# The lag table's load: third in SyncE's queue, or first on ScalarE's queue

## The diff under test

The load of the lags leaves SyncE's queue, where it was the third of 22 loads, and becomes ScalarE's first instruction, ahead of the load of its function table. Semaphore, source, destination and size stay as they are.

```diff
--- before.py
+++ after.py
@@ -315,7 +315,6 @@
 
             sp.dma_start(pk[:, 0:PK_FIRST], pack[:, 0:PK_FIRST]).then_inc(s_x, 16)
             sp.dma_start(kbd[:, 0:KB_FIRST], kbd_in[:, 0:KB_FIRST]).then_inc(s_kbd, 16)
-            sp.dma_start(lags, toe_in).then_inc(s_toe, 16)
             sp.dma_start(kbd[:, KB_FIRST:], kbd_in[:, KB_FIRST:]).then_inc(s_kbd2, 16)
             load_ternary(0, 0)
             load_ternary(0, 1)
@@ -384,6 +383,7 @@
 
         @block.scalar
         def _(act):
+            nc.scalar.dma_start(lags, toe_in).then_inc(s_toe, 16)
             nc.scalar.preload_act_table_set("silu_and_others")
             act.wait_ge(vT_done, 1)
             nc.scalar.copy(vbd[:, 0:KB_FIRST], ps[:, V0_BANK, 0:KB_FIRST]).then_inc(v_ready, 1)
```

## The computation

```python
# k = v = ctx (128 x 256: 16 groups of 8 channels, 256 positions), q = layernorm(x)
kv = jnp.einsum('bhil,bhjl->bijhl', k_, v_)
y = irfft(rfft(kv, n=2 * L) * rfft(ssm_kernel, n=2 * L))[..., :L]   # causal convolution along L
out = y + kv * D[None, None, None, :, None]
out = jnp.einsum('bijhl,bhil->bjhl', out, q_)
x = x + tanh(g_xattn[0]) * out
x = x + tanh(g_ffn[0]) * ternary_ffn(layernorm(x))      # silu(h w1q) * (h w3q) @ w2q
x = x + tanh(g_xattn[1]) * cross_attention(layernorm(x), ctx)
x = x + tanh(g_ffn[1]) * moe(layernorm(x))              # 16 experts, top 4, and a shared one
```

## Where the time went without the edit

| what | before |
|---|---|
| time, median of 3 (lowest to highest) | 86.39 us (85.78 to 86.58) |
| the profiled execution, its own time | 86.09 us |
| span of its slowest core (core 5) | 84.3 us |
| spans of the 8 cores | 82.1 to 84.3 us |
| TensorE busy | 75.8 us, 90% of the span |
| VectorE busy / ScalarE busy / GpSimd busy | 37.4 / 33.8 / 10.8 us |
| moved by DMA on core 5 | 13.93 MB |
| the lags' load in the chain that ended last | 8% of the span |

### Profiler output for the unedited kernel

One profiled execution on the slowest core, in us unless ns is written; L12 is line 12 of the kernel. 1 busy time (PEld: TensorE's weight loads), 2 busy tenths in 40 slices (PEclk: granted clock), 3 DMA queues, 4 the chain that ended last, 5 costly groups with the idle time before them and its releaser, 6 DMA issues.

```text
span 84.3 us, 1472 instructions; the slowest of 8 cores (82.1 to 84.3 us)
## 1 busy us (share of the span) xinstructions
PE 75.8 (90%) x567; PEld 60.7 (72%) x567; DVE 37.4 (44%) x102; ACT 33.8 (40%) x76; POOL 10.8 (13%) x28
## 2 busy tenths in 40 slices
PE   4899199999999869986899999999999999999970
PEld 4787099489899769964558966676868676779840
DVE  0310778598847977330147657332224041323020
ACT  6020047700692774436883134416064242535400
POOL 7020700443444500000000200000000000000000
PEclk9999999999999999999999999999999999999999
DMA  1968999999999999999995100000000000000001
GB/s 26 202 172 269 320 266 297 352 336 317 350 339 326 343 343 321 335 325 359 347 324 222 46 0 0 0 0 0 0 0 0 8 0 0 0 0 0 0 0 62
DMA packets 3318, 13.93 MB, mean 165 GB/s; under 512 B 496, under 2 KB 880, under 8 KB 2544
## 3 DMA queue, kind: packets, MB, share of 16 engines
q1 hardware_dynamic: 3312, 13.84, 51.5%
HBM read 13.71 MB, written 0.13 MB: 164 GB/s over the span
## 4 chain that ended last, share of the span: by engine, by line
PE 74%; DMA 8%; DVE 6%; ACT 4%; issue 3%; SPq 1%; POOL 1%
PE ps L938 24%; PE ps L964 12%; DMA lags<-in_lags 8%; PE ps L734 6%; PE ps L757 5%; PE ps L815 4%; PE ps L869 3%; PE ps L954 3%; PE ps L748 3%; PE ps L773 2%; ACT pexp L460 2%; PE ps L837 2%; PE ps L883 2%; PE ps L767 2%; PE ps L740 2%
## 5 line engine op out<-in xcount | busy, mean ns | idle before, releaser
L938 PE MATMUL ps<-wpair,xr 128*128 128x352 f32 x64 | 20.2, 461 | 0.0
L938 PEld LDWEIGHTS ps<-wpair,xr 128*128 128x128 f32 x64 | 11.6, 190 | 5.3
L734 PE MATMUL ps<-ones 128*128 128x128 f32 x78 | 12.8, 316 | 1.1 <-DVE ones L563 1.1
L734 PEld LDWEIGHTS ps<-ones 128*128 128x128 f32 x78 | 11.7, 228 | 1.3 <-DVE ones L563 1.1
L964 PE MATMUL ps<-wpair,gt 128*128 128x256 f32 x44 | 10.8, 379 | 0.0
L964 PEld LDWEIGHTS ps<-wpair,gt 128*128 128x128 f32 x44 | 8.2, 190 | 2.0
L691 DVE TENSOR_TENSOR pr<-ps,s 128x352 f32<-128x352 f32 x8 | 4.2, 524 | 10.5 <-PE ps L938 10.5
L482 ACT ACTIVATE sg<-pr,rs3sq 128x352 f32<-128x352 f32 x8 | 4.7, 590 | 8.1 <-DVE pr L691 8.1
L540 DVE TENSOR_TENSOR weighed_s<-ps,lags 128x1024 f32<-128x1024 f32 (+7 forms) x8 | 5.5, 749 | 4.7 <-POOL lags L367 3.9
L701 DVE TENSOR_TENSOR gg<-sg,prob 128x352 f32<-128x352 f32 x8 | 4.2, 525 | 7.1 <-ACT sg L482 6.9
L393 ACT ACTIVATE tern<-wf 128x682 fp32r<-128x682 f32 (+1 forms) x6 | 4.8, 802 | 6.3 <-DMA wf<-in_w 6.3
(11 more groups left out here) (142 smaller groups left out, 100.3 us busy)
## 6 DMA issues: line engine op xcount, KB each, us to landing
wpair<-in_pairs SPq DMA_DIRECT2D x6, 1088.0 KB, 24.3
wpair<-in_pairs SPq DMA_DIRECT2D x2, 960.0 KB, 19.8
wf<-in_w SPq DMA_DIRECT2D x4, 341.0 KB, 9.7
wf<-in_w SPq DMA_DIRECT2D x2, 384.0 KB, 12.3
ctxp<-in_wkv SPq DMA_DIRECT2D x1, 640.0 KB, 10.8
wshared<-in_shared SPq DMA_DIRECT2D x1, 608.0 KB, 32.2
lags<-in_lags SPq DMA_DIRECT2D x1, 576.0 KB, 6.8
kbd<-in_apart SPq DMA_DIRECT2D x1, 320.0 KB, 7.8
```

Source lines behind the costliest of these rows:

```text
L734: nc.tensor.matmul(ps[:, bank, 0:cols].rearrange("p (r n) -> p r n", n=P), ones, ones.unsqueeze(1).broadcast_to([P, cols // P, P]), start= ...
L938: last = nc.tensor.matmul(hbank(c, w)[:, 0:HE if c == SHARED else C2], a, b, start=n == 0, stop=n == len(terms[w]) - 1)
```

## On the chip

Slower: a run takes 4.0% more time than it did.

| | before | after |
|---|---|---|
| time, median of 4 runs each (lowest to highest) | 86.09 us (85.41 to 86.58) | 89.55 us (88.72 to 89.80) |
| ratio after / before, 95% interval | | 1.0405 (1.0342 to 1.0467) |
| the profiled execution, its own time | 86.09 us | 89.62 us |
| span of the slowest core | 84.3 us (core 5) | 87.8 us (core 7) |
| mean of the 8 spans | 83.0 us | 86.4 us |

A forecast was written before the change was run, and what follows sets the result against it. The prediction took the slowest core's first attention to wait for the lags; the gain was the smaller of 1.3 us (weighing) and about 0.9 us (w1), so 86.4 - 0.9 = 85.5 us, range 84.6 to 86.5.

The forecast's parts named there:

- the lags ended the wait of the first attention: Start of the slowest core: lags land, GpSimd adds the diagonal, and VectorE starts weighing the scores at 9.01 us.
- a load issued 0.9 us earlier lands earlier: Load of the lags: issued at about 0.7 us beside the load of x instead of 1.64 us, so weighing starts earlier.
- sharing would cost the load of x 1.2 us: Load of x, landed by 3.23 us before: sharing the transfer engines with the lags, it lands 1.2 us later.
- the scores would start at 7.2 us: TensorE's first attention scores, at 6.00 us before: they start at 7.2 us because x lands 1.2 us later.
- the first batch's scores take 0.5 us: First attention on TensorE: about 0.5 us, estimated from 24 products' 2.62 us, so weighing starts near 7.7 us, 1.3 us earlier.
- the gain is capped by the second half of w1: ScalarE waits for this ternary weight until 12.88 us, its sum precedes the gather at 14.95 us; gain limited to about 0.9 us.
- the hole in the transfers: Transfer engines, 3.85 to 4.95 us, 75 and 8 GB/s against about 300 later: filled, it gives back up to 0.95 us.
- behind the gather a change should reach the end: After the gather TensorE and VectorE hardly wait for loads, so the gain of about 0.9 us should reach the kernel's end.
- The way to slower: Start: lags crowd out x and values until about 6 us, TensorE's clock falls, about 87.3 us; chance 0.09 of over 1% slower.

## Afterwards

### Why the prediction was wrong

The main cause of the loss: the 576 KB of lags went into the transfer engines together with x and the first values, which the first attention needs before it needs the lags. On the mean core x was used 3.0 us later (6.4 us instead of 3.4) and the first values were transposed 3.5 us later (8.3 instead of 4.8), and the first attention started weighing its scores 2.5 us later. VectorE's ternary steps of w1 follow the weighing and stand ahead of x1 (x after the first attention), so x1 came 2.1 us later and the up-projection's product with the second part of x1 2.0 us later. The other 1.3 us are the up-projection at a lower granted clock.

With the lags issued first in SyncE's queue and none in ScalarE's, x was as late (6.6 us) and the kernel took 89.26 us, 1.0312 times the kernel before. With the lags on ScalarE's queue but issued at 2.15 us x was back at 3.5 us, so it was the sharing that had made it late. That run's time, 1.0144 times the kernel before instead of 1.0405, is no proof of what the early x is worth: the lags then came late, the weighing started only 0.35 us earlier than in the changed kernel, and most of what came back was the up-projection at full clock (2.8 us instead of 4.1). No run had both x and the lags as early as the kernel before with the lags on a second queue.

- That the lags ended the wait of the first attention, and that a load issued 0.9 us earlier lands earlier: right. They landed at 6.8 us instead of 8.4 on the mean core. It bought nothing, as they were no longer what was waited for.
- That sharing would cost the load of x 1.2 us: this is the step that failed. It cost 3.0 us. The prediction put the number down without working it out, though it noted that the lags have rows three times as long. The engines gave the two queues equal packets, not equal bytes: 53 of the lags and 50 of SyncE's queue in one microsecond, with 0.24 MB against 0.08 MB. With the lags cut into three loads of shorter row pieces the bytes came out even and x was used at 4.25 us, 0.8 us later than before, which is the size of cost that the prediction had assumed (1.2 us).
- That the scores would start at 7.2 us, 1.2 us later: this timed x alone, although the first values were named as sharing too. They are the second load of SyncE's queue, behind x, inherited all of x's delay, and TensorE transposes them ahead of the scores; scoring began at 10.64 us on the slowest core.
- That the first batch's scores take 0.5 us, estimated from 2.62 us for the 24 products of two batches: too little. Its third of them would be 0.87 us, and from the first score to the first weighing the changed kernel took 1.4 us on the slowest core (10.64 to 12.02 us).
- That the gain is capped by the second half of w1, whose sum stands ahead of the gather, and that w1 would come up to 0.95 us earlier as the hole in the transfers is filled: w1 did come earlier, at 11.5 us instead of 12.0 on the mean core. But it was not the cap that it was taken for. On the slowest core of the kernel before ScalarE had done w1's sum and waited 0.30 us more, for TensorE's transposes of the other values; these set the gather's start there. TensorE waited for w1's sum on two cores of eight only (0 and 3, 0.77 and 0.63 us). The row of the slowest core:

```profile
14.14 0.59 ACT L401 COPY vbd<-ps 128x512 f32<-128x512 f32 x1 [0.30 <-PE ps L740]
```

- That behind the gather a change should reach the end: the 2.0 us did, and no step behind the up-projection took any of it back (3.3 us at its last product, 3.4 us at the end). The 1.3 us that the lower clock adds on the way were no term of the forecast; a lower clock stood only in its way to slower.
- The way to slower was named, with its mechanism (long rows crowd out x and the values until 6 us, and TensorE's clock falls), and given 9% and 87.3 us. It was what happened, 2.2 us worse. The clock's part is shown: with TensorE's waits filled by products on a constant the up-projection took 2.75 us instead of 4.1, and the kernel 88.22 us, 1.0171 times the kernel before instead of 1.0405. That the waits alone bring the clock down is not: one core of the changed kernel and one of the kernel before waited as long at full clock.

The profile before could have moved the odds. The load of x is 192 KB and landed in 2.5 us, the lags 576 KB and in 6.8 us; whoever lets both start at 0.7 us has 768 KB ahead of the last packet of x if the engines share in the worst way, and at the 196 to 288 GB/s that the slices of the profile before show from 2.2 to 3.85 us, 768 KB take 2.7 to 4.0 us from 1.65 us on. By this estimate x would land between 4.4 and 5.7 us; it was used at 6.4 us. That way deserved more than a side remark.

The Trainium skill, DMA: Bandwidth & Descriptors, says under "Issuing engines are not separate DMA queues" that transfers started by ScalarE and SyncE run on the same 16 engines and interleave, and that a second issuing engine saves only the time to issue; under "Queues, rings and completion order" that each engine goes round its queues by packets. The traces agree that the queues interleave, and by packets: 53 to 50. The issue came 0.9 us earlier, and x was used 3.0 us later.

### What to carry to other kernels

An early load on a second queue isn't free: here it took its turns from what was in flight, and with its larger packets it took three quarters of the bytes. Before moving a load up, add its bytes to every load that will be in flight with it, and ask which of those is needed first; here x was used 5 us before the lags (3.4 and 8.4 us on the mean core). A queue is also an order of priority: of the orders tried here, the one queue in which the loads stand as they are used was the fastest. No run put a small load on the second queue, so what that costs stays open. And ask what stands between the work that is sped up and the next thing that needs it: here it was VectorE's work on w1, not the gather.

### What the runs showed of the hardware

- From 3.5 to 5.5 us after the change the packets of the two queues went one for one (53 to 50 and 34 to 34), and so they did with equal sizes (102 to 107), so the bytes went by packet size. It was not so in every stretch: with the lags issued at 2.15 us, 127 packets of theirs moved from 5.5 to 9 us beside 228 of SyncE's.
- A load issued on ScalarE's queue at 5.84 us, behind nine issues of SyncE, moved its first packet between 8 and 10 us; issued at 2.15 us it moved only one packet up to 4.5 us. That such a load waits behind what SyncE has issued is argued from this, not shown. The Trainium skill, DMA: Bandwidth & Descriptors, says under "Queues, rings and completion order" that the two issuing engines have rings of their own but no descriptor generator of their own, which fits.
- A table load of ScalarE doesn't hold back a load issued behind it: the issue came at 0.76 us, the table load ran from 0.73 to 2.01 us.
- The centering of x on VectorE took 1.42 us (1.54 on one core) instead of 0.41 in every run in which GpSimd added the diagonal and set vz, a buffer, to zero at the same time (8.42 to 9.76 us beside 8.48 to 9.90 us after the change), because the lags were already there. The Trainium skill, SBUF — State Buffer, section "SBUF: two separate sides", says that these two engines share one pair of ports which one of them holds for a whole instruction; the trace agrees, VectorE ended 0.14 us after GpSimd's memset. It hardly counted: on the slowest core TensorE was busy with transposes and products on a constant until 10.71 us.
- TensorE can run at half rate under a recorded clock of 1.00: in the kernel before the gather took 4.07 us on cores 5 and 7, with 1.00 recorded from 13 to 19 us, and as long on cores 0 and 1 (3.97 us on core 2), with 0.50 recorded from 13 to 17 us. On cores 3, 4 and 6 it took 2.17 us, at 1.00. The records of the granted clock did not show every slow TensorE here; the durations did. The gather of the slowest core of the kernel before:

```profile
14.95 4.07 PE L757 MATMUL ps<-weighed_s,vbd 128*32 128x256 f32 x64
```
